# A two-layer graph network on one core: one filter computed in the turned layout, an unsplit first tile, a later quarter of x

## The edit

Three parts of the diff act on different places. In hop 3 the wide item of chunks 0, 1 and 2 now also multiplies the sum by W3, still in the layout [feature, node], into the PSUM tile `weighted`; that product is copied out, turned by blocks through DRAM, and split. Their four 128-column products in `post` go. At the start the fourth quarter of x is loaded behind the sixth tile and multiplied there; the first tile (0, 0, 0) is multiplied unsplit, by one float32 product with an unsplit row of the operand. The low part of the last operand group of hop 1 is taken one ring item sooner.

```diff
-X_SPLIT = (0, 0, 1, 3)
+THIRD = 2
+THIRD_WIDE = range(3)
+X_SPLIT = (0, 0, 5, 10)
+X_LATE = 6
+PLAIN = (0, 0, 0)
-BY_BLOCKS = {(2, 0): 17, (2, 1): 18, (2, 2): 16, (2, 3): 17, (4, 0): 14}
-POSTS_AFTER = {(3, 1): 6, (4, 1): 9, **BY_BLOCKS}
+BY_BLOCKS = {(2, 0): 17, (2, 1): 18, (2, 2): 16, (2, 3): 17, (3, 0): 20, (3, 1): 20, (3, 2): 19, (4, 0): 14}
+POSTS_AFTER = {(4, 1): 9, **BY_BLOCKS}
+def in_ring(step):
+    return streamed(step[2]) and step != PLAIN
-LATE = {"stats": (1, 4), "moments": (2, 5), "shift": (4, 7), "apply": (5, 6, 8, 9), "high": 10, "low": 12}
+LATE = {"stats": (1, 4), "moments": (2, 5), "shift": (4, 7), "apply": (5, 6, 8, 9), "high": 10, "low": 11}
-def evacuation_item(hop, c):
-
-    item = BEFORE[end_of(hop, c)] + RING
-    return min(item, BEFORE[STEPS.index((hop, c, WIDE))]) if hop in LIFTS else item
+def evacuation_step(hop, c):
+
+    if hop == 3 and c in THIRD_WIDE:
+        return STEPS.index((hop, c, WIDE)) + 1
+    return end_of(hop, c)
...
# SyncE: the loads
+            for g in range(len(X_GROUPS) - 1):
+                load_x(g)
             tiles = [(c, k) for hop, c, k in tile_order(0)]
             for n, (c, k) in enumerate(tiles):
+                if n == X_LATE:
+                    load_x(len(X_GROUPS) - 1)
...
+            for c in THIRD_WIDE:
+                store_blocks(3, c)
+                load_rows(3, c)
# TensorE
+                if hop == 3 and k == WIDE and c in THIRD_WIDE:
+                    third_filter(bank, c, n)
+                    return
...
+            def third_filter(bank, c, n):
+
+                z_high, z_low = ring_high[:, n % RING, :], ring_low[:, n % RING, :]
+                product = weighted[:].rearrange("p t d -> p (t d)")
+                if c:
+                    pe.wait_ge(chunk_evacuated, 3 * CHUNKS + c)
+                nc.tensor.matmul(product, lift_low[:, THIRD, :], z_high, start=True, stop=False)
+                nc.tensor.matmul(product, lift_high[:, THIRD, :], z_high, start=False, stop=False
+                                 ).then_inc(high_used, 1)
+                pe.wait_ge(low_ready, n + 1)
+                nc.tensor.matmul(bank, lift_high[:, LIFTS[3], :], z_low, start=False, stop=False)
+
+                nc.tensor.matmul(product, lift_high[:, THIRD, :], z_low, start=False, stop=True).then_inc(low_used, 1)
+
+            def plain_product():
+                hop, c, k = PLAIN
+                pe.wait_ge(first_row_ready, 1)
+                pe.wait_ge(arrival(c, k), 16)
+                nc.tensor.matmul(sums_of(hop, c), first_row[:], adj[:, c, 0, :], start=True, stop=False)
...
-            for g in range(len(X_GROUPS)):
+            for g in range(len(X_GROUPS) - 1):
                 first_products(g)
...
+                if at == X_LATE:
+                    first_products(len(X_GROUPS) - 1)
+                if (hop, c, k) == PLAIN:
+                    plain_product()
+                    continue
# ScalarE
+                if hop == 3 and c in THIRD_WIDE:
+                    act.wait_ge(low_used, item_of(hop, c) + 1)
+                    source = weighted[:].rearrange("p t d -> p (t d)")
...
                 act.wait_ge(first_multiplied, g + 1)
+                if g == 0:
+                    nc.scalar.activation(first_row[:], product_of(g)[:, 0, :], ACT.Copy).then_inc(first_row_ready, 1)
```

More of the change, by code:

```diff
@@ L100 @@
 BEFORE = [0]
-for _, _, _k in STEPS:
-    BEFORE.append(BEFORE[-1] + streamed(_k))
+for _step in STEPS:
+    BEFORE.append(BEFORE[-1] + in_ring(_step))
 ITEMS = BEFORE[-1]
 CLOSE = {"stats": (1, 3), "moments": (2, 4), "shift": (4, 6), "apply": (5, 6, 7, 8), "high": 9, "low": 10}
-LATE = {"stats": (1, 4), "moments": (2, 5), "shift": (4, 7), "apply": (5, 6, 8, 9), "high": 10, "low": 12}
+LATE = {"stats": (1, 4), "moments": (2, 5), "shift": (4, 7), "apply": (5, 6, 8, 9), "high": 10, "low": 11}
 WIDELY = {"stats": (2, 6), "moments": (4, 8), "shift": (6, 10), "apply": (7, 8, 11, 12), "high": 13, "low": 15}
@@ L112, with item_of @@
 LIFT_STEP = (1, 2, 0)
-def evacuation_item(hop, c):
-    item = BEFORE[end_of(hop, c)] + RING
-    return min(item, BEFORE[STEPS.index((hop, c, WIDE))]) if hop in LIFTS else item
+def evacuation_step(hop, c):
+    if hop == 3 and c in THIRD_WIDE:
+        return STEPS.index((hop, c, WIDE)) + 1
+    return end_of(hop, c)
+def item_of(hop, c):
+    return BEFORE[STEPS.index((hop, c, WIDE))]
 def evacuations(n):
     return [(hop, c) for hop in range(HOPS) for c in range(CHUNKS)
-            if (hop, c) != (HOPS - 1, CHUNKS - 1) and evacuation_item(hop, c) == n]
+            if (hop, c) != (HOPS - 1, CHUNKS - 1) and BEFORE[evacuation_step(hop, c)] + RING == n]
 def norm_plan(hop, c):
@@ L170, in graph_layers @@
         turned_blocks = nc.alloc_sbuf_tensor_at("turned_blocks", [P, 2, TILES, D], F32, offset=place[0])
+        first_row = nc.alloc_sbuf_tensor_at("first_row", [P, D], F32, offset=place[0] + TILES * D * 4)
         operand_high = sb("operand_high", [P, 2, TILES, D], F32R)
@@ L177, in graph_layers @@
         par = sb("par", [P, PARAMS])
-        lift_high = sb("lift_high", [P, len(LIFTS), D], F32R)
-        lift_raw = nc.alloc_sbuf_tensor_at("lift_raw", [P, len(LIFTS), D], F32, offset=place[0])
-        lift_low = sb("lift_low", [P, len(LIFTS), D], F32R)
+        lift_high = sb("lift_high", [P, THIRD + 1, D], F32R)
+        lift_raw = nc.alloc_sbuf_tensor_at("lift_raw", [P, THIRD + 1, D], F32, offset=place[0])
+        lift_low = sb("lift_low", [P, THIRD + 1, D], F32R)
         ident = sb("ident", [P, P])
@@ L198, in graph_layers @@
         first_multiplied = sem("first_multiplied")
+        first_row_ready = sem("first_row_ready")
         x_in = sem("x_in")
@@ L296, in load, with load_x @@
                     sp.dma_start(adj[:, c, j * STREAMED + i, :], a_t[c, :, k, :]).then_inc(arrival(c, k), 16)
-            for g, (first, last) in enumerate(X_GROUPS):
+            def load_x(g):
+                first, last = X_GROUPS[g]
                 part = slice(1 + (first or LEAD), 1 + last)
                 sp.dma_start(lead[:, part, :], lead_in[:, part, :]).then_inc(lead_sems[g], 16)
+            for g in range(len(X_GROUPS) - 1):
+                load_x(g)
             tiles = [(c, k) for hop, c, k in tile_order(0)]
             for n, (c, k) in enumerate(tiles):
+                if n == X_LATE:
+                    load_x(len(X_GROUPS) - 1)
                 if n == 20:
@@ L390, in bank_free @@
                     pe.wait_ge(operand_low_ready, len(X_GROUPS))
-                elif hop in (0, 3) and c > 0:
+                elif hop == 0 and c > 0:
                     pe.wait_ge(operand_low_ready, operands(hop, c - 1))
@@ L468, in _ @@
                             post(h, chunk)
+                if at == X_LATE:
[3 more added lines that the diff above has]
+                    continue
                 if hop == 0 and c == 0:
                     for g, (first, _) in enumerate(X_GROUPS):
-                        if first == k:
+                        if max(first, 1) == k:
                             pe.wait_ge(operand_low_ready, g + 1)
@@ L498, in evacuate @@
             def evacuate(hop, c):
-                act.wait_ge(chunk_summed, hop * CHUNKS + c + 1)
+                source = sums_of(hop, c)
+                if hop == 3 and c in THIRD_WIDE:
+                    act.wait_ge(low_used, item_of(hop, c) + 1)
+                    source = weighted[:].rearrange("p t d -> p (t d)")
+                else:
+                    act.wait_ge(chunk_summed, hop * CHUNKS + c + 1)
                 before = (hop, c - 1) if c else (hop - 1, CHUNKS - 1)
@@ L512, in evacuate @@
                 elif hop < 4:
-                    nc.scalar.activation(chunk_t[:], sums_of(hop, c), ACT.Copy).then_inc(chunk_evacuated, 1)
+                    nc.scalar.activation(chunk_t[:], source, ACT.Copy).then_inc(chunk_evacuated, 1)
                 else:
@@ L568, in _ @@
                     nc.scalar.activation(lift_high[:], lift_raw[:], ACT.Copy).then_inc(lift_high_ready, 1)
-                if i < STREAMED:
+                if in_ring((hop, c, k)):
                     visits(n)
@@ L582, in _ @@
                     n += 1
-                elif hop == 0:
+                elif i == STREAMED and hop == 0:
                     act.wait_ge(arrival(c, k), 16)
@@ L654, in operand_tiles @@
                 source = {1: nodes[:, part, :], 2: turned[:]}.get(hop, weighted[:])
-                if hop == 2 and (hop, c) in BY_BLOCKS:
+                if (hop, c) in BY_BLOCKS:
                     source = turned_rows[:, (hop + 1) % 2, part, :]
@@ L743 @@
                                   np.asarray(L0_gnn_b2)[:, None], np.asarray(L1_gnn_W3)], axis=1),
-        "lifts": np.stack([np.asarray(L1_gnn_W1), np.asarray(L1_gnn_W2)], axis=1),
+        "lifts": np.stack([np.asarray(L1_gnn_W1), np.asarray(L1_gnn_W2), np.asarray(L1_gnn_W3)], axis=1),
     }
```

## The computation

```python
def _L0_gnn_ref(x, A, W1, b1, W2, b2):
    h = jax.nn.relu(jnp.matmul(A, jnp.matmul(x, W1)) + b1)
    return jax.nn.relu(jnp.matmul(A, jnp.matmul(h, W2)) + b2)

def _L1_gnn_ref(x, A, W1, W2, W3):
    A2 = A @ A
    A3 = A2 @ A
    return (A @ x @ W1 + A2 @ x @ W2 + A3 @ x @ W3) / 3.0

x = _layernorm(x + _L0_gnn_ref(x, adj, ...), axis=-1)
return _layernorm(x + _L1_gnn_ref(x, adj, ...), axis=-1)
```

## Baseline

| what | value |
|---|---|
| median of 3 runs | 253.12 us (252.58 to 253.63) |
| profiled execution: its own time | 252.85 us |
| profiled execution: its span | 251.1 us |
| TensorE matmul busy | 244.2 us, 97% |
| VectorE busy | 202.7 us, 81% |
| ScalarE busy | 191.9 us, 76% |
| TensorE's waits listed | 1.1 us at the start, three of 0.2 us |
| chain that ended last | TensorE 92%, VectorE 3%, ScalarE 2% |
| storing turned blocks to DRAM | 256 KB, 2.0 us to landing (median) |

### Profiler output for the unedited kernel

One profiled execution on the slowest core, in us unless ns is written; L12 is line 12 of the kernel. 1 busy time (PEld: TensorE's weight loads), 2 busy tenths in 40 slices (PEclk: granted clock), 3 DMA queues, 4 the chain that ended last, 5 costly groups with the idle time before them and its releaser, 6 DMA issues.

```text
span 251.1 us, 3737 instructions
## 1 busy us (share of the span) xinstructions
PE 244.2 (97%) x1132; PEld 202.9 (81%) x1132; DVE 202.7 (81%) x396; ACT 191.9 (76%) x335; POOL 16.3 (6%) x23
## 2 busy tenths in 40 slices
PE   8999999999999999999999999999999999999991
PEld 8788888888888888886888888888888888888881
DVE  0999889896789889897888869776876767798865
ACT  2998899886868887878778787767777777678950
POOL 1000000000003031120000000000000000012232
PEclk9999999999999999999999999999999999999997
DMA  6999999920000000000043112100000000301102
GB/s 238 386 387 385 387 386 387 397 115 0 0 3 1 1 0 3 0 0 1 0 123 50 52 31 69 17 0 1 1 3 0 0 0 3 84 1 42 43 3 84
DMA packets 22532, 23.12 MB, mean 92 GB/s; under 512 B 11888, under 2 KB 12784, under 8 KB 22384
## 3 DMA queue, kind: packets, MB, share of 16 engines
q1 hardware_dynamic: 22224, 22.55, 26.4%
q10 hardware_dynamic: 288, 0.33, 0.4%
HBM read 20.51 MB, written 2.36 MB: 91 GB/s over the span
## 4 chain that ended last, share of the span: by engine, by line
PE 92%; DVE 3%; ACT 2%; issue 1%; POOLq 0%; POOL 0%; DVEq 0%; ACTq 0%
PE filters L445 19%; PE filters L438 19%; PE filters L439 19%; PE pair L445 9%; PE pair L438 9%; PE pair L439 9%; PE weighted L413 3%; ACT ring_high L581 1%; PE filters L454 1%; DVE ring_low L706 1%; PE turned L415 1%; PE pair L384 1%; DVE operand_low L662 1%; POOLq L143 0%; POOL rstd L371 0%
## 5 line engine op out<-in xcount | busy, mean ns | idle before, releaser
L706 DVE TENSOR_TENSOR ring_low<-adj,ring_high 128x512 fp32r<-128x512 f32 x240 | 159.7, 687 | 30.9 <-ACT ring_high L581 28.1
L581 ACT ACTIVATE ring_high<-adj 128x512 fp32r<-128x512 f32 x240 | 148.1, 629 | 31.6 <-PE filters L439 14.8
L438 PE MATMUL filters<-ring_high,operand_low 128*128 128x512 f32 x156 | 61.8, 396 | 0.0
L445 PE MATMUL filters<-ring_low,operand_high 128*128 128x512 f32 x156 | 61.0, 391 | 0.2 <-DVE ring_low L706 0.2
L439 PE MATMUL filters<-ring_high,operand_high 128*128 128x512 f32 x156 | 60.8, 390 | 0.0
L445 PEld LDWEIGHTS filters<-ring_low,operand_high 128*128 128x128 f32 x156 | 29.3, 188 | 7.0 <-DVE ring_low L706 0.9
L439 PEld LDWEIGHTS filters<-ring_high,operand_high 128*128 128x128 f32 x156 | 29.3, 188 | 5.7
L438 PEld LDWEIGHTS filters<-ring_high,operand_low 128*128 128x128 f32 x156 | 29.3, 188 | 5.6
L445 PE MATMUL pair<-ring_low,operand_high 128*128 128x512 f32 x84 | 32.9, 392 | 0.2 <-DVE ring_low L706 0.2
L438 PE MATMUL pair<-ring_high,operand_low 128*128 128x512 f32 x84 | 33.1, 393 | 0.0
L439 PE MATMUL pair<-ring_high,operand_high 128*128 128x512 f32 x84 | 32.7, 390 | 0.0
(11 more groups left out here) (84 smaller groups left out, 207.4 us busy)
## 6 DMA issues: line engine op xcount, KB each, us to landing
adj<-a_t SPq DMA_DIRECT2D x48, 256.0 KB, 9.7
resident_raw<-a_t SPq DMA_DIRECT2D x16, 256.0 KB, 9.7
scratch<-turned_blocks SPq DMA_DIRECT2D x5, 256.0 KB, 2.0
turned_rows<-scratch SPq DMA_DIRECT2D x20, 64.0 KB, 2.5
nodes<-x_rows SPq DMA_DIRECT2D x1, 1024.0 KB, 11.6
lead<-lead_in SPq DMA_DIRECT2D x3, 256.0 KB, 3.4
out_rows<-nodes SPq DMA_DIRECT2D x3, 256.0 KB, 2.4
lead<-lead_in ACTq DMA_DIRECT2D x1, 192.0 KB, 3.0
```

The source lines that it names most:

```text
L438: nc.tensor.matmul(bank, y_low, a_high, start=first, stop=False)
L445: used = nc.tensor.matmul(bank, y_high, a_low, start=False, stop=last)
L581: nc.scalar.activation(ring_high[:, n % RING, :], source, ACT.Copy).then_inc(high_ready, 1)
L706: nc.vector.tensor_tensor(ring_low[:, n % RING, :], source, ring_high[:, n % RING, :].bitcast(F32), ALU.subtract).then_inc(low_ready, 1)
```

## Measured

The edit hardly moved the run time (-0.46%).

The changed kernel takes 251.95 us (median of 7 runs, 251.57 to 252.37) against 253.12 us before (7 runs, 252.58 to 253.63): a ratio of 0.9954, 95% interval 0.994 to 0.9968, or 1.17 us (0.46%) less. Its profiled execution took 251.57 us, that of before 252.85 us.

The account below looks back on a forecast made before the run. The prediction took TensorE to bound the kernel. Third filter -0.6 us, sooner low part -0.3 us and start -0.4 us summed to -1.3 us, giving 251.8 us, range 251.0 to 252.8.

Parts of the forecast that it names:

- third filter: Hop 3, three chunks: each loses four float32 products (0.89 us together), gains three 512-column ones (0.683 us); -0.6 us.
- low part: Stalls before the post at 171.40 us: an operand's low part taken one item sooner wins back perhaps 0.3 us.
- start: First tiles: with x's last quarter later and one tile unsplit, the seventh begins at 13.2 us, not 13.6; -0.4 us.
- TensorE as the bound: Whole kernel: the chain of waits runs through TensorE nearly everywhere; 48 products fill the 10.93 us between two posts.
- The trip through DRAM as the strongest danger: Chunk 2, before hop 4: store and loads at 9.7 us each would make hop 4 wait, about 255 us; slower 0.08.

## Looking back

### Why the prediction was right, and which of its terms were not

The forecast was 251.8 us, in a range of 251.0 to 252.8, as a sum of -0.6 us (third filter), -0.3 us (low part) and -0.4 us (start); measured were 251.95 us against 253.12 us, ratio 0.9954 (0.994 to 0.9968). The main cause is products that TensorE no longer has to do and waits that it no longer has: of the 1.26 us between the two traces 0.56 lie in hop 3 (from its first wide item to its last post), where three products of 0.23 us stand for four of 0.89 us together, and 0.51 in hop 2 (from the last post of hop 1 to there). Only 0.19 lie at the start, and that is no more than the old start varies by itself: in four traces of kernels that have it the first post came between 23.10 and 23.34 us. That the sum came out this close is partly luck: in these two traces hop 2 gave 0.21 us more than forecast and the start 0.21 us less.

**TensorE as the bound: right.** Two posts in hop 1 keep their distance of 11.37 us, and what is won in hop 2 and hop 3 reaches the end: the last post of hop 3 comes 1.23 us sooner and the span is 1.3 us shorter.

**Third filter, -0.6 us: right, mechanism and size.** Four float32 products, 0.89 us together, gave way to three 512-column ones, 0.70 us together, in three chunks. With this part alone hop 3 took 28.69 us for 29.26 before, and the kernel 252.63 us, ratio 0.9981 (0.997 to 0.9992). The copies and block turns added to ScalarE and VectorE cost nothing in hops 3 and 4. The forecast left out that W3 has to be split too: VectorE's low part of the filters took 0.55 us instead of 0.42, in hop 1, and hop 2 was 0.08 us longer with the third filter alone (three kernels with the same hop 2 differ by 0.07), 0.21 us longer when it stood beside the sooner low part.

**The trip through DRAM as the strongest danger: it did not come.** The forecast's way to 255 us had the store and the loads take 9.7 us each, as loads in a full queue do. Loads of turned rows landed in 2.6 us (median), stores in 2.0, and ScalarE's 1.3 us of waiting for the rows stayed off TensorE.

**Low part, -0.3 us: right by itself, too small in company.** Taken alone it shortened hop 2 by 0.33 us: the operand's low part was ready at 119.13 us before, when TensorE wanted it 0.27 us sooner, and the tile's low part that it overtook had two products more of time. In the whole change hop 2 lost 0.51 us. The rest appears only together with the new start: the start alone took 0.05 us from hop 2, low part and third filter without the start 0.12 us, all three 0.51. What differs in the traces is a pause of VectorE, about 0.4 us long, before one tile: the old start has it and the new one has not at that place, where VectorE sat idle 0.35 us and not 0.70. With the start alone the pause falls one tile later, and hop 2 keeps its length but for the 0.05 us. With -0.33 for the low part, +0.21 for the longer split and -0.39 when the start is added, hop 2 adds up to -0.51 us. The last two are read from traces; no edit took the split or the pause out by itself.

**Start, -0.4 us: the mis-sized term.** The forecast let the seventh tile begin at 13.2 us instead of 13.6, and it did, at 13.27 instead of 13.62. The failing step is that this gain was carried to the end unchanged, with VectorE's order as the only limit. In the chain of waits the gap at that product is already 0.27 us (13.51 for 13.78): right behind float32 products the timeline shows a product 0.24 us ahead of its place in the chain, and at the same tile before 0.16. The tiles from there to the first post took 9.60 us instead of 9.52, so 0.19 us were left at the first post. Nor was VectorE's order the limit: with the third quarter of x split behind the sixth tile the first post came at 23.07 instead of 23.11 us and the time stayed 251.95 us. The chain of the changed kernel begins at the landing of the fourth tile, 8.8 us, which ScalarE, VectorE and TensorE then follow; the forecast had no term for it. With all of x loaded ahead of the tiles, and nothing else changed, ScalarE waited 1.78 us for the second tile, the first post of that execution came at 24.23 us, and the median was 252.25 us.

**What the start is worth stays rough.** The profiled execution's time less the first post is 229.55 us before and 228.46 us after (228.40 and 228.51 in the two kernels that differ from the changed one only at the start). That is 1.09 us less, so that of the 1.17 us between the medians some 0.1 us is left for the first 23 us. With the start alone the medians differ by 0.5 us (ratio 0.998, 0.9966 to 0.9994), of which 0.05 in hop 2, and taking it out of the changed kernel costs 0.5 us (252.46 for 251.95), of which 0.39 in hop 2. Between 0.1 and 0.5 us is what these runs allow for the first 23 us. The medians of the three parts taken alone add up to 0.25 + 0.54 + 0.54 = 1.33 us, against 1.17 for the whole; with intervals this wide they neither show nor exclude that the parts act on each other.

### What to carry to other kernels

Price a matmul by the distance to the next start and not by its shown duration: exchanging four products of 0.89 us together for three of 0.70 us together gave what the subtraction said, to 0.05 us, on an engine that was busy 97% of the time. Look at what a new operand costs far ahead of its use, too: here the longer split of the filters in hop 1 came back in hop 2. Where an engine waits on the last entry of another's queue, look for an entry ahead of it that is needed later; here swapping the two took 0.33 us from hop 2 and cost nothing that shows. Count the win of one wait only: a wait of 0.27 us at the product of a tile just ahead stayed. A gain at the start of a kernel is to be measured from several executions, since the same load landed 0.64 us apart in two traces. The stretch behind the second chunk can be compared between two single traces: from its post to the last one of hop 1 the eight traces agree to 0.01 us.

### What the runs showed of the hardware that was not expected

**VectorE pauses about 0.4 us, and 0.7 us later an instruction transfer shows.** Ahead of the tile at 117 us in hop 2 the profile shows VectorE's pause with no releaser, and one transfer of an instruction queue, q14, shortly after. For the kernel before, the DMA view from 116 to 120 us, 40 slices of 0.1 us:

```profile
GB/s 0 0 0 0 0 0 0 0 0 0 0 0 0 0 0 0 0 0 0 82 0 0 0 0 0 0 0 0 0 0 0 0 0 0 0 0 0 0 0 0
...
q14 instruction: 1, 0.01, 0.8%
```

The transfer lies in the slice at 117.9 us, 0.7 us behind the end of the pause at 117.22. In the three other kernels with the old start the distance is the same (117.03 and 117.7, 117.43 and 118.1, 117.74 and 118.4). With the start alone VectorE, which has one tile less to split, pauses one tile later, before 118.15 us, and the transfer is at 118.8. In the changed kernel the transfer is at 117.9 and 0.7 us ahead of it VectorE is busy, so no pause shows. That a refill of VectorE's instructions makes the pause was read from these traces and not tried by an edit, and the profile doesn't say which engine a transfer of q14 serves. The Trainium skill, "Runtime: NRT & Kernel Launch", section "Instruction fetch mechanics", says that instructions come in blocks of 16 KiB and that crossing such a boundary is mostly hidden. The trace agrees in part: the profile of before counts nine packets with 0.15 MB on instruction queue q8, some 16 KB each, but eleven with 0.09 MB on q14, some 8 KB each, and a pause of 0.4 us on the chain of waits is not hidden.

**The spread between executions is made while the adjacency tiles are loaded.** The first sixteen product records took 2.10 to 2.73 us in the eight traces. In the packed traces the granted clock of TensorE is first recorded at its full level (2.4 GHz) between 4.51 and 5.83 us, behind warm-up products that began at 1.05 us in all of them, and the eight traces stand in the same order by this time and by the time of those sixteen records; with the old start the first post follows in that order too (23.10, 23.10, 23.30 and 23.34 us). The fourth tile could be rounded from 8.82, 8.96 or 9.46 us in three kernels with the same loads, and the first post came between 23.07 and 23.69 us in them. One late tile of the second chunk cost 0.55 us in the kernel with the start put back. Behind that the traces repeat: the stretch from the second post to the last one of hop 1 to 0.01 us, and hop 3 to 0.01 us among kernels with the same products there.
